# Rounding the first pair of queries head by head in a cross-attention and feed-forward kernel

### Which function is being tuned?

```python
x = x + cross_attention(layernorm(x), ctx_768)      # 4 heads of 128, 224 queries, 750 keys, fp32
x = x + bitlinear(square(relu(bitlinear(n, w_gate))) * bitlinear(n, w_up), w_down)   # n = layernorm(x), 512 -> 2048 -> 512
# scores: softmax((q @ Wq.T) @ (kv @ Wk.T).T * 128 ** -0.5), per head
# bitlinear: rows rounded to 8 bits, weights rounded to -1, 0, 1 by their mean
```

### What was edited?

The two heads of every query pair lie in separate banks of the slot, at columns 0 and 512, where they lay side by side in one bank at 0 and 224. The pair ("Q", 0, 0) joins the list of units made in parts, with head 0 as its first part: TensorE signals after head 0's matmuls, ScalarE rounds head 0 and then head 1 (224 columns each), and VectorE lowers them likewise. The scores of head 0 wait for the high and low part of head 0 alone, the scores of head 1 for the second part as before. The other three query pairs keep one instruction for both heads on ScalarE and on VectorE, which now reads across two banks. Units in parts signal their low part by a semaphore of its own.

```diff
--- before.py
+++ after.py
@@ -73,8 +73,8 @@
 
 SLOTS = 4
 
-IN_PARTS = (("T", 1, 2, 1), ("T", 1, 3, 0), ("T", 1, 3, 1))
-PART = KT // 2
+IN_PARTS = (("Q", 0, 0), ("T", 1, 2, 1), ("T", 1, 3, 0), ("T", 1, 3, 1))
+PART = {"T": KT // 2, "Q": 1}
 SPLIT = ("V", "T", "PV", "K", "XT", "Q")
 
 
@@ -525,7 +525,7 @@
         vchain = sem("vchain")
         units_filled = sem("units_filled")
         hi_done = sem("hi_done")
-        part_filled, part_hi_done = sem("part_filled"), sem("part_hi_done")
+        part_filled, part_hi_done, part_lo_done = (sem(n) for n in ("part_filled", "part_hi_done", "part_lo_done"))
         lo_done = sem("lo_done")
         max_done = sem("max_done")
         exp_done = sem("exp_done")
@@ -693,8 +693,8 @@
                         xt_hi[:, :, a[0], :], xt_lo[:, :, a[0], :], 1.0)
             if kind == "Q":
                 heads = slice(2 * a[0], 2 * a[0] + 2)
-                hi, lo = (z[:, heads, :].rearrange("p h n -> p (h n)") for z in (q_hi, q_lo))
-                return u[:, 0:2 * LQ], hi, lo, ATT_SCALE
+                return (u[:, 0:2 * BANK].rearrange("p (h n) -> p h n", h=2)[:, :, 0:LQ],
+                        q_hi[:, heads, :], q_lo[:, heads, :], ATT_SCALE)
             if kind == "T":
                 return (u[0:KR, TR].rearrange("p (t n) -> p t n", t=KT),
                         pt_hi[:, :, a[1], :], pt_lo[:, :, a[1], :], 1.0)
@@ -831,8 +831,9 @@
                     src, hi, _, factor = copied(slot, *u)
                     if u in IN_PARTS:
                         act.wait_ge(part_filled, IN_PARTS.index(u) + 1)
-                        nc.scalar.activation(hi[:, 0:PART], src[:, 0:PART], ACT.Copy).then_inc(part_hi_done, 1)
-                        hi, src = hi[:, PART:], src[:, PART:]
+                        n = PART[u[0]]
+                        nc.scalar.activation(hi[:, 0:n], src[:, 0:n], ACT.Copy, scale=factor).then_inc(part_hi_done, 1)
+                        hi, src = hi[:, n:], src[:, n:]
                     act.wait_ge(units_filled, j + 1)
                     nc.scalar.activation(hi, src, ACT.Copy, scale=factor).then_inc(hi_done, 1)
                     if u in RAW:
@@ -875,6 +876,11 @@
                 for q in range(QT):
                     ins = nc.vector.tensor_tensor(x1[b][:, q, :], x1[b][:, q, :], bias[:], ALU.add)
                 ins.then_inc(biased_by["vector"], 1)
+
+            def low_of(src, hi, lo, factor):
+                if factor == 1.0:
+                    return nc.vector.tensor_tensor(lo, src, hi.bitcast(fp32), ALU.subtract)
+                return nc.vector.scalar_tensor_tensor(lo, src, factor, hi.bitcast(fp32), ALU.mult, ALU.subtract)
 
             def row_stats(n, q):
 
@@ -1090,14 +1096,11 @@
                     src, hi, lo, factor = copied(slot, *u)
                     if u in IN_PARTS:
                         dve.wait_ge(part_hi_done, IN_PARTS.index(u) + 1)
-                        nc.vector.tensor_tensor(lo[:, 0:PART], src[:, 0:PART], hi[:, 0:PART].bitcast(fp32), ALU.subtract)
-                        src, hi, lo = src[:, PART:], hi[:, PART:], lo[:, PART:]
+                        n = PART[u[0]]
+                        low_of(src[:, 0:n], hi[:, 0:n], lo[:, 0:n], factor).then_inc(part_lo_done, 1)
+                        src, hi, lo = src[:, n:], hi[:, n:], lo[:, n:]
                     dve.wait_ge(hi_done, split(u))
-                    if factor == 1.0:
-                        ins = nc.vector.tensor_tensor(lo, src, hi.bitcast(fp32), ALU.subtract)
-                    else:
-                        ins = nc.vector.scalar_tensor_tensor(lo, src, factor, hi.bitcast(fp32), ALU.mult, ALU.subtract)
-                    ins.then_inc(lo_done, 1)
+                    low_of(src, hi, lo, factor).then_inc(lo_done, 1)
                 elif u[0] == "G":
                     products(slot, *u[1:])
                 elif u[0] == "WS":
@@ -1242,7 +1245,7 @@
                 elif kind == "Q":
                     for n in range(2):
 
-                        to = u[:, n * LQ:(n + 1) * LQ]
+                        to = u[:, n * BANK:n * BANK + LQ]
                         head = slice((2 * a[0] + n) * HD, (2 * a[0] + n + 1) * HD)
                         for k in range(KD):
                             nc.tensor.matmul(to, w_lo["Q"][:, k, head], xt_flat[0][:, k], start=k == 0, stop=False)
@@ -1251,6 +1254,8 @@
                             wait_low_part(("XT", b, QT - 1))
                         for k in range(KD):
                             last = nc.tensor.matmul(to, w_hi["Q"][:, k, head], xt_flat[1][:, k], start=False, stop=k == KD - 1)
+                        if n == 0 and ("Q", b, a[0]) in IN_PARTS:
+                            last.then_inc(part_filled, 1)
                 elif kind == "S":
                     h_, q = a
                     rows = slice(q * QR, (q + 1) * QR)
@@ -1258,7 +1263,9 @@
                         to, keys_at = u[0:QR, BANK - CA + first:BANK - CA + first + n], slice(first, first + n)
                         nc.tensor.matmul(to, q_hi[:, h_, rows], k_lo[:, h_, keys_at], start=True, stop=False)
                         nc.tensor.matmul(to, q_hi[:, h_, rows], k_hi[:, h_, keys_at], start=False, stop=False)
-                    if q == 0:
+                    if q == 0 and h_ % 2 == 0 and ("Q", b, h_ // 2) in IN_PARTS:
+                        pe.wait_ge(part_lo_done, IN_PARTS.index(("Q", b, h_ // 2)) + 1)
+                    elif q == 0:
                         wait_low_part(("Q", b, h_ // 2))
                     for first, n in KEYS:
                         to, keys_at = u[0:QR, BANK - CA + first:BANK - CA + first + n], slice(first, first + n)
@@ -1269,7 +1276,7 @@
                         at = TR.start + t * QR
                         last = nc.tensor.transpose(u[0:KR, at:at + QR], probs[:, h_ % 2, q, t * KR:(t + 1) * KR],
                                                    ident[0:QR, 0:QR])
-                        if t == PART - 1 and ("T", b, h_, q) in IN_PARTS:
+                        if t == PART["T"] - 1 and ("T", b, h_, q) in IN_PARTS:
                             last.then_inc(part_filled, 1)
                 elif kind == "PV":
 
@@ -1277,7 +1284,7 @@
                     for t in range(KT):
                         if a[0] == 0 and t % 2 == 0:
                             wait_low_part(("V", b, t // 2))
-                        if t == PART:
+                        if t == PART["T"]:
                             wait_high(("T", b, a[0], QT - 1))
                         nc.tensor.matmul(to, v_lo[:, t, head], pt_flat[0][:, t], start=t == 0, stop=False)
                         nc.tensor.matmul(to, v_hi[:, t, head], pt_flat[0][:, t], start=False, stop=False)
@@ -1355,7 +1362,11 @@
                     wait_high(("XT", b, QT - 1))
                 if kind == "S" and a[1] == 0:
                     wait_low_part(("K", b, a[0]))
-                    wait_high(("Q", b, a[0] // 2))
+                    queries = ("Q", b, a[0] // 2)
+                    if a[0] % 2 == 0 and queries in IN_PARTS:
+                        pe.wait_ge(part_hi_done, IN_PARTS.index(queries) + 1)
+                    else:
+                        wait_high(queries)
                 if kind == "T":
                     engine, count = done_by(NORMALISED, b, *a)
                     pe.wait_ge(normalised_by[engine], count)
```

### What did one profiled run look like?

One profiled execution on the slowest core, in us unless ns is written; L12 is line 12 of the kernel. 1 busy time (PEld: TensorE's weight loads), 2 busy tenths in 40 slices (PEclk: granted clock), 3 DMA queues, 4 the chain that ended last, 5 costly groups with the idle time before them and its releaser, 6 DMA issues.

```text
span 168.9 us, 2709 instructions; the slowest of 8 cores (167.2 to 168.9 us)
## 1 busy us (share of the span) xinstructions
PE 162.6 (96%) x1021; PEld 125.5 (74%) x1021; DVE 134.8 (80%) x267; ACT 126.4 (75%) x194; POOL 4.3 (3%) x9
## 2 busy tenths in 40 slices
PE   6999999989999999999999999999999999998993
PEld 2688878879998999999888777998775444443762
DVE  1353799779899699937799878999989989999832
ACT  4363988659987869996978579798978878998400
POOL 1000030000000000000000000050000000000000
DMA  4899999998000007998004999500310040057331
GB/s 142 205 303 283 339 324 330 336 235 242 21 2 0 0 4 223 252 305 273 6 0 126 248 310 295 126 0 2 84 29 0 0 113 2 0 124 143 80 122 62
DMA packets 12940, 24.03 MB, mean 142 GB/s; under 512 B 6288, under 2 KB 7184, under 8 KB 11392
## 3 DMA queue, kind: packets, MB, share of 16 engines
q1 hardware_dynamic: 12928, 23.87, 49.6%
HBM read 20.72 MB, written 0.92 MB: 128 GB/s over the span
## 4 chain that ended last, share of the span: by engine, by line
PE 70%; DMA 10%; ACT 9%; DVE 6%; issue 3%; SPq 0%; DVEq 0%; ACTq 0%
PE slot L1126 12%; DMA arrived<-in_wffn 10%; PE slot L1305 5%; PE slot L1344 4%; PE slot L1270 4%; PE slot L1417 3%; PE slot L1176 3%; PE slot L1259 3%; PE slot L1260 2%; PE slot L1265 2%; ACT up_int L758 2%; PE slot L1310 2%; PE slot L1248 2%; PE slot L1282 2%; PE slot L1253 2%
## 5 line engine op out<-in xcount | busy, mean ns | idle before, releaser
L749 ACT ACTIVATE unused<-arrived 128x2048 int8<-128x2048 f32 x12 | 22.9, 1906 | 3.2 <-DMA arrived<-in_wffn 3.2
L1305 PE MATMUL slot<-gate_cut,xqT 128*128 128x512 bf16 x48 | 18.2, 380 | 0.0
L1305 PE MATMUL slot<-up_cut,xqT 128*128 128x512 bf16 x48 | 18.2, 379 | 0.0
L828 ACT ACTIVATE probs<-slot,negmax 112x750 f32<-112x750 f32 x16 | 14.0, 881 | 3.2 <-DVE negmax L1080 3.0
L1080 DVE TENSOR_REDUCE negmax<-slot 112x1 f32<-112x750 f32 x16 | 14.5, 930 | 0.8 <-PE slot L1265 0.7
L1097 DVE TENSOR_TENSOR turned_lo<-slot,turned_hi 125x672 fp32r<-125x672 f32 (+2 forms) x20 | 14.5, 750 | 0.4 <-ACT turned_hi L837 0.4
L837 ACT ACTIVATE turned_hi<-slot 125x672 fp32r<-125x672 f32 (+2 forms) x20 | 12.3, 654 | 1.2 <-PE slot L1270 1.1
L1097 DVE TENSOR_TENSOR k_lo<-slot,k_hi 128x750 fp32r<-128x750 f32 x8 | 7.3, 933 | 6.5 <-ACT k_hi L837 6.5
L1282 PE MATMUL slot<-turned_hi,v_lo 125*128 125x224 f32 x48 | 11.5, 280 | 0.9 <-DVE turned_lo L1097 0.4
L1270 PE MATMUL slot<-ident,probs 112*125 112x112 f32 x96 | 12.2, 274 | 0.0
L1126 PE MATMUL slot<-wV_hi,kv_lo 128*125 128x512 f32 x30 | 12.0, 400 | 0.0
(11 more groups left out here) (161 smaller groups left out, 425.6 us busy)
## 6 DMA issues: line engine op xcount, KB each, us to landing
arrived<-in_wffn SPq DMA_DIRECT2D x12, 1024.0 KB, 13.0
kv_raw<-in_kvT SPq DMA_DIRECT2D x4, 375.0 KB, 10.0
wQ_raw<-in_wqT SPq DMA_DIRECT2D x1, 1024.0 KB, 11.1
wO_raw<-in_woT SPq DMA_DIRECT2D x1, 1024.0 KB, 15.0
xln<-in_x SPq DMA_DIRECT2D x2, 448.0 KB, 11.7
x<-in_x SPq DMA_DIRECT2D x2, 448.0 KB, 17.1
wK_raw<-in_wkT SPq DMA_DIRECT2D x3, 256.0 KB, 6.0
wV_raw<-in_wvT SPq DMA_DIRECT2D x3, 256.0 KB, 8.7
```

What stands on the lines that cost most here:

```text
L749: nc.scalar.activation(unused[:], arrived[:, p, :], ACT.Abs, accum_out=sums[:, m, p:p + 1])\
L828: nc.scalar.activation(probs[:, u[2] % 2, u[3], :], psum[slot][0:QR, WIDE], ACT.Exp, bias=negmax[:, i:i + 1], accum_out=rowsum[:, i:i + 1] ...
L1305: last = nc.tensor.matmul(u[:, n * BANK:n * BANK + D], xqT[:, k, tile_rows(b)], side(m, k, a[0]), start=k == 0, stop=k == KD - 1)
```

### What were the times without the change?

| quantity | value |
|---|---|
| time, median of 2 runs | 171.41 us (170.99 to 171.84) |
| time of the profiled execution | 170.67 us |
| its span, slowest core (core 4) | 168.9 us |
| spans of the 8 cores | 167.2 to 168.9 us, granted TensorE clock 1.000 on all |
| TensorE matmul busy | 162.6 us (96%) |
| VectorE busy | 134.8 us (80%) |
| ScalarE busy | 126.4 us (75%) |
| GpSimd busy | 4.3 us (3%) |
| chain that ended last | PE 70%, DMA 10%, ACT 9%, DVE 6%, issue 3% |

### What was predicted before the run?

The prediction took TensorE to work without pause at the first scores but for one 0.68 us gap. Starting value less gap plus low part gave 171.41 - 0.68 + 0.1 = 170.8 us, range 170.0 to 171.7.

### Faster or slower?

New time over old: 0.9942, so faster.

| | before | after |
|---|---|---|
| median, runs alternated on the same chips | 170.94 us (20 runs) | 169.88 us (21 runs) |
| ratio to before, 95% interval | | 0.9942 (0.9925 to 0.9958) |
| spans of the 8 cores in the profiled execution | 167.2 to 168.9 us | 167.0 to 168.0 us |
| time of the profiled execution | 170.67 us | 169.83 us |

The kernel became faster by 0.58%; of 170.94 us that is 0.99 us, between 0.72 and 1.28 us by the interval. One run of each kernel took over 189 us at a lower granted clock; the ratio leaves it out.

What follows compares the result with a forecast made beforehand.

Steps and rivals of the forecast that it cites:

- the mechanism: At the first scores, ScalarE rounds head 0 while TensorE fills head 1, so the scores can follow at 35.23 us.
- the starting value: Time of the whole kernel before the change, taken as 171.41 us, from which the forecast subtracts.
- the pause: TensorE's idle gap between the pair's last query matmul and the first score matmul, put at 0.68 us and to be removed.
- The third term, the low part: At head 0's scores, waiting for VectorE's lowered head 0 costs nothing to 0.11 us; entered as 0.1 us.
- What was gained was to survive until the end: From 36 to 60 us VectorE and ScalarE are not full, so the 0.68 us should survive that stretch.
- the last weight loads: Late chain, 16.88 us from 91.79: loads issued behind rounding should start earlier by about as much as the pause.
- The added pieces: One more instruction each on ScalarE and VectorE, at most another 0.54 and 0.62 us.
- The loss in the late loads: Late weight wait grows by 1.7 us against 0.7 gained, giving 172.4 us; chance of slower by over 2% is 0.02.

### Why was the prediction right and where it was wrong?

The prediction was a gain of about 0.6 us, to 170.8 us, with a range from 170.0 to 171.7 us. Measured were 169.88 us, which is 0.12 us below the range and 0.95 us below the sum behind the prediction (171.41 - 0.68 + 0.1 = 170.83 us). The ratio to the kernel before was 0.9942 (0.9925 to 0.9958), a gain of 0.99 us (0.72 to 1.28). The direction and the mechanism were right. Two terms of the sum were mis-sized, the starting value by 0.47 us and the pause by 0.16 us; 0.32 us of the miss stay without a source in the traces. The third term, the low part, passed its bound of 0.11 us, and its net size was right by luck.

**The cause.** TensorE no longer stands still before the first scores. After the last query matmuls of a pair it had waited until ScalarE had rounded both heads together, and the first score matmul came 1.29 us after the start of the last four query matmuls. After the change it comes after 0.45 us, since head 0 is rounded while head 1 is filled. With the new layout in two banks but no rounding by head, the kernel took as long as before (ratio 1.0001). With the work cut by head but the first scores made to wait for both heads, 0.19 us came back of 0.75 us, because the last piece on ScalarE is 0.36 us long instead of 0.54 us. The rest is the wait itself. The 0.75 us are the gain at the start of the second query pair, on all eight cores.

**The pause was put at 0.68 us; it was 0.84 us.** This is one step that failed. 0.68 us is the idle time between the end of one matmul and the start of the next, as the matmul row has it. But matmuls overlap: the four before the pause last 0.61 us together, and without a pause the next one starts 0.45 us after their start, not 0.61. The row of the weight loads showed the pause at nearly its full length in the kernel before (slowest core, timeline 32.5 to 46.5 us):

```profile
35.88 0.17 PEld L1259 LDWEIGHTS slot<-k_lo,q_hi 128*112 128x112 f32 x1 [0.83 <-issue]
```

In the kernel whose first scores waited for both heads it was the same: 0.66 us from start to start, 0.65 us on the weight loads, 0.49 us on the matmul row. The Trainium skill, "Perfetto Trace Analysis", section "Identifying the Most-Contended Engine", says that the busy share of matmuls is no good measure of how close a kernel is to the roofline, since pipelined instructions look smaller in the trace, and takes the busy share of the weight loads (with the FLOPs reached) instead. For these two pauses, too, the trace shows the weight loads to be the better witness, 0.83 against 0.68 us and 0.65 against 0.49 us.

**The low part of head 0 was to cost between nothing and 0.11 us; it cost 0.17 us.** This is a smaller step that failed. When head 0's high part was ready (33.55 + 0.36 = 33.91 us, kernel after), VectorE was still lowering the values (33.28, 1.23 us) and had the output weights, 0.68 us, next in its list. With that second step moved behind the pair, four score units took 4.11 us instead of 4.28 us. Before the change they took 4.18 us. Of the 0.07 us above 4.11, 0.06 are an after-effect of the pause: the second score matmul came 0.29 us after the first (36.20 - 35.91) and not 0.23 us as after the change (34.92 - 34.69). This is the second one before the change:

```profile
36.20 0.40 PE L1260 MATMUL slot<-k_hi,q_hi 128*112 128x512 f32 x1
```

That after-effect went with the pause, so the four units grew by 0.10 us net, which is the term 0.1 of the sum. The term came out right by luck: 0.17 us of new stop less 0.07 us that the prediction did not have. About half of the 0.17 us is the wait (0.09 us); the other half goes with the weight load, which started together with the stopped matmuls and otherwise runs 0.1 us ahead. The low part could not be left whole: with the high part alone made by head, only 0.17 us of the gain remained.

**What was gained was to survive until the end: right, on cores that wait for no load.** At the second query unit the gain is 0.75 us on all eight cores; at the end the quickest core has 0.75 us, the median one 0.60 us. The prediction let the last weight loads start earlier by about the pause; their last issue came 0.74 us earlier, on seven of eight cores. The added pieces (0.36 us twice for 0.54 us on ScalarE, 0.68 us for 0.62 us on VectorE) were far under the bounds of 0.54 and 0.62 us extra that I had allowed, and cost TensorE nothing that the traces show. The loss in the late loads that I had named as the way to a slower kernel did not come. One core lost 0.42 us at about 47 us: its input for the keys of the second batch kept ScalarE idle for 1.35 us and had been 13.33 us under way. None of the eight cores before had lost time there, nor did any in the four experiments; with one execution of each, whether the earlier scores make this likelier is open.

**The starting value was 171.41 us; it was 170.94 us.** This is the other step that failed, and the largest part of the miss. 171.41 was the median of only 2 runs (170.99 and 171.84), and the profiled execution of the very same kernel, 170.67 us, lay below both. Later 20 runs gave 170.94 us and 35 runs, beside the experiments, 170.73 us. From 170.94 us, a pause of 0.84 us less the 0.10 us by which the four score units grew gives 170.20 us, inside the range; the 0.32 us from there to 169.88 us are the rest of the miss.

**What stays open.** The traces show 0.75 us; the times say 0.99 us. 0.75 lies inside the interval, at its low edge. Other figures of the same kernels side with the traces: against the 35 runs beside the experiments (170.73 us) the changed kernel is 0.85 us faster, and the mean span of the eight cores, in the median execution, is 168.1 us in those 35 and 167.4 us after the change, 0.7 us less. So most of the difference probably lies in the 20 runs of the starting kernel and not in a second source of gain; no experiment shows which. The kernel with the output weights' step moved shows 0.92 us in its trace and 0.68 us (0.27 to 1.09) in its times, so the times scatter to both sides of what the traces show. What scatters is visible: in the traces of the six kernels the first query unit starts between 31.3 and 32.8 us, core by core, and late loads set the cores up to 0.9 us apart, while the time is that of the slowest of eight.

### What carries over to other kernels?

- Where TensorE fills a result for two readers and the first reader needs one half only, cut the copy out of PSUM at that half and wait for that alone; but cut every step of the copy that the reader needs. Here both the high and the low part were needed: the high part alone kept 0.17 of 0.75 us.
- Size a pause of TensorE from start to start of its instructions, or by the idle time of its weight loads, and not from the idle time of its matmul row. Add 0.06 to 0.09 us, as measured here, for a stop that keeps a weight load from running ahead.
- For a change of half a per cent, take differences between two marks on the same core. Until the first late load they agreed within 0.02 us on eight cores, where the times needed 20 runs for 0.3 us. And give the starting value the width of its own runs.

### What did the runs show of the hardware?

A stop costs TensorE more than its wait. Released by VectorE's low part, two matmuls took 0.42 us to the next unit after the change, and 0.43 us with the high part alone made by head, instead of 0.34 us without a stop. In both their weight load started with them and not 0.1 us ahead, which is the likely reason. Behind the pause before the change, with the weight load 0.03 us ahead, the first matmul took 0.29 us to the next instead of 0.23 us. In the Trainium skill, "TensorE: Matmul & The Clock Gate", section "Step-by-step: what each phase is for", weight loads can be pulled ahead of matmuls in flight; the rows agree, since in the kernel with the output weights' step moved the load starts at 35.81 us, together with the matmul before it (35.81, 0.27 us), and its own matmul at 35.92 us.

Half of a pair is more than half of the work on ScalarE: 224 columns took 0.36 us and 448 columns 0.54 us. On VectorE they took 0.38 and 0.62 us, but two halves back to back together only 0.68 us. Reading two stretches of 224 columns from two banks in one instruction took 0.54 us on ScalarE and 0.62 us on VectorE, as 448 columns from one bank did.
